# 96 transfers between partitions for the first tile's q and k, and causal masks of full width

**Profile.** How to read it: one execution, slowest core, us unless ns; L and a number is a source line. 1 busy time by engine, 2 the same in 40 slices (tenths; PEclk the granted TensorE clock), 3 DMA queues, 4 the chain that set the end, 5 groups by cost and what they waited for, 6 DMA issues and landing times.

```text
span 644.8 us, 13993 instructions
## 1 busy us (share of the span) xinstructions
PE 592.1 (92%) x5424; PEld 289.0 (45%) x5424; DVE 420.1 (65%) x677; ACT 371.3 (58%) x790; POOL 88.9 (14%) x157
## 2 busy tenths in 40 slices
PE   7888599899999988999999999999999999999977
PEld 4435355444445443444444444434443444443444
DVE  2557466868666687787787787677577777820145
ACT  1003233246546654367777777688676666879632
POOL 1000000302031220001101101102011111212142
PEclk8869758899999999599999999999999999999999
DMA  5695732432343501010010010010010000000010
GB/s 190 149 175 170 127 82 98 140 106 75 100 146 71 109 20 36 1 46 1 11 37 1 11 37 1 2 45 1 2 45 2 18 2 19 1 2 19 1 42 33
DMA packets 22911, 34.99 MB, mean 54 GB/s; under 512 B 3800, under 2 KB 10840, under 8 KB 22712
## 3 DMA queue, kind: packets, MB, share of 16 engines
q1 hardware_dynamic: 20940, 31.73, 18.7%
q10 hardware_dynamic: 1908, 2.38, 2.0%
HBM read 23.34 MB, written 11.80 MB: 54 GB/s over the span
## 4 chain that ended last, share of the span: by engine, by line
PE 63%; DVE 11%; ACT 3%; issue 2%; POOL 2%; DMA 0%; ACTq 0%; DVEq 0%; POOLq 0%
PE bank L1182 19%; PE bank L1162 13%; PE bank L1133 10%; DVE part_max L930 7%; PE bank L1242 4%; PE bank L1260 4%; PE bank L1157 2%; PE bank L1216 2%; PE bank L1091 2%; ACT probs L794 2%; PE bank L1128 2%; PE bank L1232 1%; PE bank L1101 1%; PE bank L1253 1%; PE bank L1198 1%
## 5 line engine op out<-in xcount | busy, mean ns | idle before, releaser
L930 DVE TENSOR_REDUCE part_max<-bank 128x2 f32<-128x1024 f32 (+3 forms) x309 | 322.2, 1068 | 105.4 <-PE bank L1133 103.1
L794 ACT ACTIVATE probs<-bank 128x512 f32<-128x512 f32 (+1 forms) x576 | 297.3, 573 | 111.8 <-PE bank L1162 98.8
L1182 PE MATMUL bank<-probs,vt 128*17 128x256 f32 (+1 forms) x2432 | 177.7, 370 | 3.0 <-ACT yT_sb L817 2.9
L1162 PE MATMUL bank<-qaug,kaug 54*128 54x512 f32 (+3 forms) x640 | 148.3, 464 | 1.1 <-DVE part_max L930 0.3
L1133 PE MATMUL bank<-kaug,qaug 52*128 52x512 f32 (+3 forms) x640 | 135.2, 426 | 9.0 <-DVE part_max L930 2.6
L1162 PEld LDWEIGHTS bank<-qaug,kaug 54*128 54x128 f32 x640 | 63.3, 192 | 69.2 <-issue 38.6
L1133 PEld LDWEIGHTS bank<-kaug,qaug 52*128 52x128 f32 x640 | 66.2, 197 | 23.3 <-DVE part_max L930 8.3
L1182 PEld LDWEIGHTS bank<-probs,vt 128*17 128x17 f32 x2432 | 42.5, 96 | 75.5 <-issue 54.4
L1128 PE MATMUL bank<-halves_sb 64*128 64x128 bf16 (+1 forms) x512 | 35.4, 217 | 10.2 <-DVE part_max L930 7.2
L1157 PE MATMUL bank<-halves_sb 64*128 64x128 bf16 (+1 forms) x512 | 34.9, 217 | 10.1 <-DMA qaug<-shift_rows 6.0
L1091 PE MATMUL bank<-hT,wqkv_sb 128*128 128x512 f32 x64 | 38.9, 749 | 1.7 <-ACT hT L769 1.7
(11 more groups left out here) (135 smaller groups left out, 444.8 us busy)
## 6 DMA issues: line engine op xcount, KB each, us to landing
qk_parts<-stage SPq DMA_DIRECT2D x16, 512.0 KB, 3.6
kaug<-qk_parts SPq DMA_DIRECT2D x42, 128.0 KB, 4.1
qaug<-qk_parts SPq DMA_DIRECT2D x72, 64.0 KB
work_sb<-x SPq DMA_DIRECT2D x14, 128.0 KB, 2.2
out<-work_sb SPq DMA_DIRECT2D x14, 128.0 KB, 1.7
xin<-x SPq DMA_DIRECT2D x3, 512.0 KB, 4.1
vt<-wmod SPq DMA_DIRECT2D x2, 512.0 KB, 3.6
wqkv_sb<-wqkv SPq DMA_DIRECT2D x1, 768.0 KB, 8.4
```

The lines of the kernel that those rows point to most:

```text
L794: act.activation(probs[:, at + par, 0:w], bank[:, BANK["scores", m + par, 0], 0:w], ACT.Exp, scale=SCALE).then_inc(exp_done, 1)
L930: ins = dve.tensor_reduce(part_max[:, n % 2, :, SUBS * pr + s, c], bank[:, first:first + 2, 0:w], AX.X, ALU.max)
L1162: ins = pe.matmul(bank[:, BANK[name, m + par, 0], col:col + w], kaug[rows, 2 * g + pr, TOK * kb:TOK * (kb + 1)], qaug[rows, 2 * g + pr, TO ...
L1182: ins = pe.matmul(bank[32 * hh:32 * hh + VC, ACC, query:query + w], vt[:, kb, GROUP * g + hh, :], probs[:, GROUP * (chunk % RING_CHUNKS) + ...
```

**Timings so far.**

| | before |
|---|---|
| median of 3 runs (lowest to highest) | 645.54 us (640.55 to 646.56) |
| the profiled execution: its time / its span | 646.56 us / 644.8 us |
| TensorE matmul (PE) busy | 592.1 us, 92% |
| VectorE (DVE) / ScalarE (ACT) busy | 420.1 us, 65% / 371.3 us, 58% |
| share of the chain that ended last: PE / DVE / ACT | 63% / 11% / 3% |
| PE busy in 37 to 57 us, in 57 to 130 us | 17.22 of 20 us, 61.07 of 73 us |
| PE busy in 130 to 300 us, in 300 to 600 us | 159.12 of 170 us, 291.46 of 300 us |
| idle of PE ahead of the mask products of the scan / of the scores | 10.2 us / 10.1 us |

**Task.**

```python
mod = (_silu(c) @ wmod).reshape(1, 6, 1, -1)
sa, ca, ga, sb, cb, gb = ...            # six vectors of 256
h = _layernorm(x) * (1 + ca) + sa
q, k, v = jnp.split(h @ W_qkv, 3, axis=-1)          # 16 heads of 16
attn = q @ k.T / math.sqrt(16) + alibi_bias + causal_mask    # per head, 2048 x 2048
y = softmax(attn) @ v
x = x + ga * (y @ W_o)
h = _layernorm(x) * (1 + cb) + sb
x = x + gb * ffn(h)                                 # router, 8 experts, LoRA
```

**Patch.** The parts of q and k of tile 0 no longer go to memory. `move` sends them from `stage` to their partitions of `qaug` and `kaug`, 16 partitions of 512 values (32 KB) in each transfer: 48 for q on ScalarE's queue and 48 for k on SyncE's, in groups of 12, 12 and 24 on each. Before it were 4 stores and 18 gathers for each of q and k. The last group (`move` 4 and 5) stands where the last gathers stood, ahead of the projection of tile 1. The split of tile 1 waits for the moves that read the same buffer of `stage`. Apart from that, the second half of each mask product, which covered 64 of 128 columns, covers all 128, in the scan and in the scores.

```diff
-    for j in range(CH):
-        steps += [("qk", 0, j), ("split", 0, j), ("store", 0, j)]
-    steps += [("ln stats", 1, 0), ("rstd1", 1, 0), ("v", 0, 0), ("v out", 0, 0), ("gather q", 0, 0), ("gather k", 0, 0),
-              ("v", 0, 1), ("v out", 0, 1), ("gather q", 0, 1), ("gather k", 0, 1)]
+    steps += [("qk", 0, 0), ("split", 0, 0), ("move", 0, 0), ("qk", 0, 1), ("split", 0, 1), ("move", 0, 1),
+              ("ln stats", 1, 0), ("rstd1", 1, 0), ("v", 0, 0), ("v out", 0, 0), ("move", 0, 2), ("move", 0, 3),
+              ("v", 0, 1), ("v out", 0, 1)]
     for j in range(CH, 2 * CH):
-        steps += [("qk", 0, j), ("split", 0, j), ("store", 0, j)]
+        steps += [("qk", 0, j), ("split", 0, j)]
...
-    steps += [("gather q", 0, 2), ("gather k", 0, 2), ("qk", 1, 0), ("split", 1, 0)]
+    steps += [("move", 0, 4), ("move", 0, 5), ("qk", 1, 0), ("split", 1, 0)]
...
+        def move(queue, a, semaphore):
+
+            first, pairs, keys = (0, 2, 4)[a // 2], (2, 2, 4)[a // 2], a % 2
+            aug, parts = (kaug, K_PART) if keys else (qaug, Q_PART)
+            i = 2 * (first // 4) + keys
+            for pair in range(first, first + pairs):
+                for par in range(2):
+                    h = 2 * (pair % 4) + par
+                    for k in range(3):
+                        row = SIDE * par + ROW_QK + HD * k
+                        queue.dma_start(aug[row:row + HD, pair, 0:TILE].bitcast(f32),
+                                        stage[HD * h:HD * (h + 1), i, parts[k], :]).then_inc(semaphore, 16)
...
+                if name == "move" and a % 2:
+                    sp.wait_ge(qk_split, (2, 2, 4)[a // 2])
+                    move(sp, a, k0_in[a // 2])
...
+                elif name == "move" and a % 2 == 0:
+                    act.wait_ge(qk_split, (1, 1, 3)[a // 2])
+                    move(act, a, q0_in[a // 2])
...
-                    if i >= STAGE:
-                        dve.wait_ge(stored[i % STAGE], 16 * (i // STAGE))
+                    if n == 1:
+
+                        for k in (0, 1) if a < 2 else (2,):
+                            dve.wait_ge((k0_in if a % 2 else q0_in)[k], 16 * (24 if k == 2 else 12))
+                    elif n:
+                        dve.wait_ge(stored[i % STAGE], 16 * (n - 1))
...
-                    for half in (0, 1) if diag else ():
-                        skip = SIDE * half
+                    for half in range(2 if diag else 0):
                         for par in range(2):
                             side = slice(SIDE * par, SIDE * (par + 1))
-                            pe.matmul(scan_bank(r, par)[:, w - TOK + skip:w], halves_sb[side, 0, half, :],
-                                      halves_sb[side, 1, half, skip:], start=(half == 0), stop=False,
-                                      skip_group_check=True)
+                            pe.matmul(scan_bank(r, par)[:, w - TOK:w], halves_sb[side, 0, half, :],
+                                      halves_sb[side, 1, half, :], start=(half == 0), stop=False, skip_group_check=True)
...
-                        for half in (1, 0) if diag else ():
-                            n_cols = TOK if half else SIDE
+                        for half in range(2 if diag else 0):
                             for par in range(2):
                                 side = slice(SIDE * par, SIDE * (par + 1))
-                                pe.matmul(bank[:, BANK[name, m + par, 0], col:col + n_cols],
-                                          halves_sb[side, 0, half, :], halves_sb[side, 2, half, 0:n_cols],
-                                          start=(half == 1), stop=False, skip_group_check=True)
+                                pe.matmul(bank[:, BANK[name, m + par, 0], col:col + TOK],
+                                          halves_sb[side, 0, half, :], halves_sb[side, 2, half, :],
+                                          start=(half == 0), stop=False, skip_group_check=True)
```

More of the change, by code:

```diff
@@ L616, in _ @@
             for name, n, a in STEPS:
-                if name == "store":
+                if name == "move" and a % 2:
+                    sp.wait_ge(qk_split, (2, 2, 4)[a // 2])
+                    move(sp, a, k0_in[a // 2])
+                elif name == "store":
                     i = 2 * CH * n + a
@@ L645, in _ @@
                 elif name == "gather k":
-                    if n and a == 0:
+                    if a == 0:
                         alibi_rows(n)
[L648 to L652, removed]
-                    for par in range(2):
[L654 to L660, removed]
+                    half, i, first = a // 3, a % 3, 4 * (a // 3)
+                    sp.wait_ge(stored[2 * half + 1], 16 * n)
+                    for par in range(2):
+                        r = SIDE * par + ROW_QK + HD * i
+                        sp.dma_start(kaug[r:r + HD, first:first + 4, TILE * n:TILE * (n + 1)].bitcast(f32),
+                                     scratch[1, K_PART[i], 2 * HD * first:2 * HD * (first + 4),
+                                             TILE * n:TILE * (n + 1)]
+                                     .rearrange("(p two d) t -> two d p t", two=2, d=HD)[par])\
+                            .then_inc(k_in[n][half], 16)
                 elif name == "gather q" and n:
-                    sp.wait_ge(stored[2 * (a // 2)], 16 * (ORDER[n] + 1))
+                    sp.wait_ge(stored[2 * (a // 2)], 16 * ORDER[n])
                     sp.wait_ge(scores_psum, turn_end(GROUPS * (n - 1) + a))
@@ L770, in _ @@
                                    scale=modc[:, 0, a:a + 1], bias=modc[:, 1, a:a + 1]).then_inc(hT_ready, 1)
-                elif name == "gather q" and n == 0:
-                    act.wait_ge(stored[2 * (a // 2)], 16)
-                    q_rows(act, 0, 2 * a, 4 if a == 2 else 2, q0_in[a])
+                elif name == "move" and a % 2 == 0:
+                    act.wait_ge(qk_split, (1, 1, 3)[a // 2])
+                    move(act, a, q0_in[a // 2])
                 elif name == "v out":
@@ L1113, in _ @@
                             pe.wait_ge(alibi_in[new], 16 * (4 if new else 6))
-                            pe.wait_ge(k_in[new][g // 2] if new else k0_in[min(g, 2)], 16 * 6)
+                            if new:
+                                pe.wait_ge(k_in[new][g // 2], 16 * 6)
+                            else:
+                                pe.wait_ge(k0_in[min(g, 2)], 16 * (24 if g > 1 else 12))
                         if p:
@@ L1117, in _ @@
                         else:
-                            pe.wait_ge(q0_in[min(g, 2)], 16 * 6)
+                            pe.wait_ge(q0_in[min(g, 2)], 16 * (24 if g > 1 else 12))
                     bank_free(name, r, 0)
```

**Estimate beforehand.** TensorE was taken to bound the kernel, busy 291.46 of 300 us from 300 us on. The time before, 645.5 us, plus 0.6 us for the prologue and 3.9 us for the masks gave 650 us, range 643 to 656 us.

**Outcome.** The kernel now needs 0.64% more time.

| | before | after |
|---|---|---|
| median of 20 runs (lowest to highest) | 645.59 us (640.15 to 652.6) | 648.75 us (644.33 to 656.3) |
| ratio after / before, 95% interval | | 1.0064 (1.004 to 1.0089) |
| the profiled execution: its time / its span | 646.56 / 644.8 us | 653.28 / 651.5 us |
| PE busy | 592.1 us, 92% | 589.2 us, 90% |
| DMA engines busy, 20 to 37 us / 37 to 57 us | 89% / 76% | 40% / 46% |

The account below looks back on a forecast made before the run.

Parts of the forecast that it names:

- 0.6 us for the issuing ahead of tile 1: Prologue: ScalarE's first 24 transfers, at 0.47 us each, and the v copies delay tile 1's modulation from 31.83 us: +0.6 us.
- 3.9 us for the masks: Scan and scores: 256 counted mask products, 0.038 us more each, at most 9.7 us; 40% taken as unhidden, 3.9 us.
- The last 24: Prologue: ScalarE's last group of transfers takes 11.3 us, 34.0 to 45.3 us, before the shift-row copy at 47.30 us.
- The scan gains nothing by earlier keys: Prologue: the scan began at 37.15 us, when TensorE's projection products ended, so it did not wait for the gathers.
- the saved traffic to memory lies off the path: Prologue: dropping the trips of q and k through memory saves no time, since the scan did not wait for gathers.
- The other side: Whole kernel: wider masks vanish in waits and weight loads, earlier shift rows cut a 6.0 us wait; about 642 us.

**Why the prediction was right.**

The time, its direction and the range were right: 650 us were predicted (643 to 656 us), 648.75 us measured, a ratio of 1.0064. The mechanism was right in part only: the sum of 0.6 us for the issuing ahead of tile 1 and 3.9 us for the masks came out by luck, because its two terms were wrong in opposite ways.

The main cause of the loss is the number of transfers. Each one held the engine that issues it for 0.63 to 0.69 us, 48 on ScalarE and 48 on SyncE. On ScalarE this makes the projection of tile 1 late; on SyncE it frees late the staging buffers into which VectorE splits tile 1's q and k. With the 96 transfers of 16 partitions replaced by 32 of 48 partitions, the same bytes, the loss was gone: a median of 641.35 us, a ratio to the kernel before of 0.9977 (0.9925 to 1.0028). With the 96 transfers alone, without the wide masks, the ratio was 1.012 (1.0067 to 1.0173).

1. *An issue costs 0.47 us, so the modulation of tile 1 (ScalarE's step that makes the input of tile 1's projection) slips by 0.6 us.* This is the step that failed. The figure came from six gathers out of memory; the transfers between partitions took 0.63 to 0.69 us each. The modulation began 17.4 us after the first split of tile 0, and 13.3 us before the change, so the term was 4.1 us and not 0.6 us. The mechanism was seen and its size was not: the two groups of 12 took 15.2 us (7.68 + 7.55) instead of 11.3 us. Half a us of these 3.9 us came back, because ScalarE issues while its copy of v runs (the copy began at 28.30 us, the next issue at 28.33 us), where the prediction set them one behind the other.

2. *The last 24 end at 45.3 us, and ScalarE is free for the copy of the shift rows (a turn's row maxima, on their way to `qaug`).* Wrong by the same price: they ended at 52.3 us, and the copy followed at once, at 52.34 us instead of 47.30 us. Most of these 5.0 us came down from the late projection: the product that the copy reads ended at 51.25 us (50.98 + 0.27), so the issuing itself held it for 1.1 us.

3. *Nothing was said of SyncE and of the staging buffers.* The 48 transfers of k kept SyncE until 54.5 us, and the diff makes the splits of tile 1 wait for them. With only k moved by transfers, the modulation was on time, yet the last split of tile 1 waited 5.21 us for the last transfer and the kernel took 1.0095 times the time before (1.0063 to 1.0127); with only q moved, 1.0106 times (1.0051 to 1.0161). The two delays overlap, so relieving only one queue gave nothing back.

4. *The scan gains nothing by earlier keys, and the saved traffic to memory lies off the path.* Right as far as the runs show: with 32 transfers, when q and k arrive early and the 4 stores (two each for q and k) and 36 gathers are saved as well, the ratio is 0.9977, with 1 inside its interval.

5. *The wide masks cost 3.9 us of TensorE's time.* Wrong: with the wide masks alone the ratio was 0.9996 (0.9961 to 1.0032), where 3.9 us would be 1.006. The step took the difference of two mean durations, 196 to 199 ns and 236 ns, for a cost of the engine. Matmuls overlap, and the product behind the masks begins 0.10 us after the first of them with either width. The Trainium skill (TensorE: Matmul & The Clock Gate, Back-to-back issue gap) says that the spacing in a stream of weight loads and matmuls is set by both; the traces agree that the columns alone do not set it here, 0.10 us in both. That the weight loads hide the width is not shown.

6. *The other side: masks that vanish, and shift rows that land earlier, about 642 us.* Its first half came true; its second hardly did, the one wait for the shift rows was still 5.2 us, against 6.0 us. It left out what cost the time, the issuing.

How much of the loss is due to TensorE's granted clock was not taken apart: two measurements of the same change gave 0.6% (20 runs) and 1.3% (4 runs, 0.4% to 2.2%).

**What to carry to other kernels.**

Count the issues on each queue, price one by its own kind of transfer, and add up what stands behind them in the same instruction stream; here a transfer of 16 partitions cost its issuer as much as one of 48. Ask also who waits for the buffers that the transfers read, for a queue that seems off the path comes back through their release. Price a wider matmul by the distance to the start of the next one, not by the difference of the mean durations.

**What the runs showed of the hardware.**

- The time to issue a transfer between partitions did not depend on its rows: 0.63 to 0.69 us for 16 partitions of 2 KB, 0.62 to 0.72 us for 48. A gather from memory took 0.47 us in the kernel before. While the other queue issued transfers between partitions it took 0.56 to 0.62 us on ScalarE (3.36/6, 3.72/6) and 0.50 to 0.62 us on SyncE (3.00/6, 7.41/12); the reason was not looked for.
- 32 columns could be added to a mean mask product (64 more in every second one) without moving the next product: 0.10 us from the first mask product to the product behind it, with either width.
- Ahead of the v projection of tile 1 TensorE waited 2.16 us in the first profile of the changed kernel and 5.85 us with only k moved. Its 16 matmuls then took 6.23 and 5.01 us, at a granted clock of 0.57 (60 to 65 us) and 0.50 (55 to 60 us). After waits of 1.05 to 1.22 us, in the other three runs that moved q or both, they took 3.72 us at 1.00, the upper level. A second profile of the changed kernel is one of these three, so the same kernel paid 2.5 us more in one run than in another; that the wait brought the clock down was not tested.
